# A sparse attention layer on one core: POOL waits for its last gather after every 12 software transfers

### Which function is being tuned?

```python
def _transformer_conv(x, adj, Wq, bq, Wk, bk, Wv, bv, Ws, bs, Wb):
    n = x.shape[0]
    q = (x @ Wq + bq).reshape(n, H, C)
    k = (x @ Wk + bk).reshape(n, H, C)
    v = (x @ Wv + bv).reshape(n, H, C)
    attn = jnp.einsum('nhc,mhc->hnm', q, k) / np.float32(np.sqrt(C))
    mask = adj == 0.0
    neg = jnp.where(mask[None], -jnp.inf, attn)
    m = jnp.max(neg, axis=-1, keepdims=True)
    all_inf = jnp.isneginf(m)
    e = jnp.where(mask[None], 0.0, jnp.exp(neg - jnp.where(all_inf, 0.0, m)))
    denom = jnp.sum(e, axis=-1, keepdims=True)
    alpha = e / jnp.where(denom == 0.0, 1.0, denom)
    out = jnp.einsum('hnm,mhc->hnc', alpha, v)
    out = jnp.transpose(out, (1, 2, 0)).reshape(n, C * H)
    x_r = x @ Ws + bs
    beta = jax.nn.sigmoid(jnp.concatenate([out, x_r, out - x_r], axis=-1) @ Wb)
    return beta * x_r + (1.0 - beta) * out

x = _layernorm(x + _transformer_conv(x, adj, ...), axis=-1)
```

### What was edited?

A counter is kept while the program is built. Before each gather, each store of rows and each group of scatters, it is asked whether the transfers since the last pause, with those to come, would be more than 12. If so, POOL first waits until the last gather that it issued has landed, and the counter starts again. Waits that POOL makes for other reasons do not start it again. By this plan there are 96 pauses. The transfers, their order and their sizes stay as they are.

```diff
+RUN = 12
...
+            begun = {"since": 0, "last": None}
+
+            def pause_after(n):
+                if begun["since"] + n > RUN and begun["last"] is not None:
+                    k, s = begun["last"]
+                    pool.wait_ge(gathered[k % FLIGHT], slots_landed(k) - 16 * (HELD[k] - 1 - s))
+                    begun["since"] = 0
+                begun["since"] += n
+
             def scatter_records(w):
+                pause_after(len(WINDOWS[w]))
                 pool.wait_ge(x_placed[w], 16)
...
             def store_rows(p):
                 r = p % RECS
+                pause_after(1)
                 pool.wait_ge(y_ready, p)
...
                     if s == plain(k):
                         col, n = FOLD_AT, P
+                    pause_after(1)
+                    begun["last"] = (k, s)
                     nc.gpsimd.indirect_dma_start(
```

### What did one profiled run look like?

The page is one execution under the profiler, slowest core; times in us unless marked ns, Lnnn a source line. Parts: engine busy times, 40 slices in busy tenths (PEclk is TensorE's granted clock), DMA queues, the critical chain, the costliest instruction groups (busy, mean ns, idle before and its releaser), DMA issues.

```text
span 2162.3 us, 20047 instructions
## 1 busy us (share of the span) xinstructions
PE 1168.8 (54%) x4636; PEld 692.0 (32%) x4696; DVE 1307.7 (60%) x3389; ACT 838.7 (39%) x1595; POOL 1175.2 (54%) x1711
## 2 busy tenths in 40 slices
PE   6204656457665554558546565664755653351464
PEld 5102333224343332334324333342322332240243
DVE  6648786645875486466727564567463846582366
ACT  2305242234643263343725462455443644130112
POOL 4543655456257656666555657456445444557271
PEclk9556676667766677676857766577676766565555
DMA  8828854547676466666847765677575655224230
GB/s 316 337 61 271 285 190 179 195 165 268 224 247 222 166 238 227 230 232 249 306 150 255 266 236 198 215 253 249 202 276 184 226 200 200 68 63 103 57 91 15
DMA packets 130037, 438.70 MB, mean 203 GB/s; under 512 B 26567, under 2 KB 61198, under 8 KB 97150
## 3 DMA queue, kind: packets, MB, share of 16 engines
q1 hardware_dynamic: 76510, 297.15, 37.4%
q0 software_dynamic: 52832, 136.07, 20.8%
q10 hardware_dynamic: 576, 4.19, 0.5%
HBM read 417.93 MB, written 19.44 MB: 202 GB/s over the span
## 4 chain that ended last, share of the span: by engine, by line
DVE 27%; issue 22%; another core or an unknown queue 17%; PE 12%; ACT 10%; DVEq 9%; ACTq 1%; DMA 1%; POOL 0%; SPq 0%; POOLq 0%
ACT s_mask L1009 5%; DVE s_raw L1234 4%; DVEq L1282 3%; DVE s_kv L1232 3%; DVE s_wtop L1281 3%; PE s_acc L987 3%; DVE s_kv L1258 2%; PE s_ps_w L815 2%; DVE s_top L1325 2%; ACT s_diag L1026 2%; PE s_ps_key L893 1%; DVEq L1429 1%; DVE s_d_max L1440 1%; DVEq L1331 1%
## 5 line engine op out<-in xcount | busy, mean ns | idle before, releaser
L785 POOL DMA_INDIRECT s_kv<-kv_rows,s_rec_in x1023 | 1025.5, 1002 | 794.5 <-issue 328.8
L815 PE MATMUL s_ps_w<-s_mask,s_bit_w 128*128 128x512 bf16 x1003 | 370.9, 513 | 333.8 <-ACT s_mask L1009 172.2
L1009 ACT ACTIVATE s_mask<-s_adj_in 128x2048 bf16<-128x2048 f32 x252 | 478.3, 1900 | 138.8 <-remote 88.0
L987 PE MATMUL s_acc<-s_kv,ident 128*128 128x128 f32 x2032 | 333.0, 331 | 185.5 <-issue 112.4
L987 PEld LDWEIGHTS s_acc<-s_kv,ident 128*128 128x128 f32 x2032 | 316.4, 244 | 215.2 <-issue 123.6
L815 PEld LDWEIGHTS s_ps_w<-s_mask,s_bit_w 128*128 128x128 bf16 x1008 | 108.8, 119 | 544.5 <-issue 285.4
L1036 ACT COPY s_xs<-s_ps_x 128x128 f32<-128x128 f32 x63 | 16.5, 262 | 377.7 <-remote 181.0
L1232 DVE TENSOR_TENSOR s_kv<-s_kv,s_ps_q 128x1536 f32<-128x1536 f32 (+15 forms) x76 | 147.2, 1936 | 16.7 <-DMA s_kv<-kv_rows,s_rec_in 9.2
L1234 DVE TENSOR_REDUCE s_raw<-s_kv 128x48 f32<-128x1536 f32 (+15 forms) x76 | 147.1, 1935 | 9.8 <-issue 4.5
L1258 DVE TENSOR_TENSOR s_kv<-s_kv,s_ps_q 128x1536 f32<-128x1536 f32 (+15 forms) x76 | 146.8, 1931 | 3.5 <-ACT s_ps_q L1048 0.9
L1440 DVE TENSOR_REDUCE s_d_max<-s_ps_key 128x1 f32<-128x1024 f32 x32 | 39.2, 1225 | 158.9 <-remote 119.2
(11 more groups left out here) (281 smaller groups left out, 1573.0 us busy)
## 6 DMA issues: line engine op xcount, KB each, us to landing
s_adj_in<-in_adj SPq DMA_DIRECT2D x248, 1024.0 KB
s_kv<-kv_rows,s_rec_in POOLq DMA_INDIRECT x1023
kv_rows<-s_kv SPq DMA_DIRECT2D x16, 512.0 KB, 7.6
s_rec_in<-node_records SPq DMA_DIRECT2D x55, 106.0 KB
s_kv<-in_x_cols SPq DMA_DIRECT2D x4, 1024.0 KB, 8.8
s_adj_in<-in_adj ACTq DMA_DIRECT2D x4, 1024.0 KB
s_d_in<-in_x_cols SPq DMA_DIRECT2D x8, 512.0 KB
s_d_v<-kv_rows SPq DMA_DIRECT2D x8, 512.0 KB
```

What stands on the lines that cost most here:

```text
L785: nc.gpsimd.indirect_dma_start(out=kv[0:n, START[k] + s], out_offset=None, in_=kv_dram[:, :], in_offset=bass.IndirectOffsetOnAxis(ap=rec_i ...
L815: last = nc.tensor.matmul(w[:], bit_w[:, slab], mask[:, k % 2, s * WORD:(s + 1) * WORD], start=False, stop=(slab == SLABS - 1))
L987: last = nc.tensor.matmul(acc[:, c * D:(c + 1) * D], ident[:], kv[:, START[k] + s, D:2 * D], start=(s == 0), stop=(s == plain(k) - 1))
L1009: nc.scalar.activation(mask[:, q % 2], adj_in[:, q % ADJ_RING], ACT.Sign, accum_out=edges[:, t, h:h + 1]).then_inc(masked, 1)
```

### How long did it take before?

| | |
|---|---|
| time, median of 3 | 2139.12 us (2135.24 to 2142.98) |
| span of the profiled execution | 2162.3 us |
| busy: PE, DVE, ACT, POOL | 1168.8, 1307.7, 838.7, 1175.2 us |
| gathers (L785, POOL) | 1023, 1002 ns each, 1025.5 us busy, 794.5 us idle before them |
| software DMA queue | 52832 packets, 136.07 MB, 20.8% of 16 engines' span |
| hardware DMA queue q1 | 76510 packets, 297.15 MB, 37.4% of 16 engines' span |
| chain that ended last | DVE 27%, issue 22%, another core or an unknown queue 17%, PE 12%, ACT 10%, DVEq 9%, POOL 0% |

### Did it help?

The edit saved 8.1% of the run time.

The changed kernel takes 1967.60 us (median of 4, 1957.04 to 1970.61), against 2140.12 us of the kernel before on the same chip (2135.24 to 2142.98): a ratio of 0.9192 with a 95% interval of 0.9148 to 0.9236, 172.5 us less. Ratios and their intervals are taken from each kernel's fast runs, those within 1.5% of its fastest one, and medians from all its runs. The plan has 97 pauses; the 96 named ahead of the prediction left out one that falls into the last six stores of rows.

A forecast was written before the change was run, and what follows sets the result against it. The prediction took engines held behind POOL's unbroken software transfers as the bound, the unnamed queue holding 17% of the chain. Stalls returned -130 us and exposed pauses cost +80 us: -50 us, from 2139 to 2089 us, range 2020 to 2165.

The forecast's parts named there:

- the engines stood behind POOL's runs: At VectorE, ScalarE and TensorE: completions or fetches stand behind POOL's software transfers until it leaves off; VectorE idles 261.6 us.
- half of VectorE's 261.6 us of unnamed waits would come back: At VectorE's waits for unnamed releases: runs capped at 12 transfers, 15.7 us, shorten stalls, giving -130 us, mostly on the path.
- the 96 pauses would cost POOL some 290 us: At POOL's 96 planned pauses: each costs about 3 to 4 us, some 290 us in all.
- 80 us of it would be exposed: At POOL: 210.2 us of waiting behind TensorE's sums pays for pauses; 80 us stays, mostly in first gathers after a record.
- The strongest other side: At the unnamed waits: adjacency loads set them, stalls stay, pauses add 80 us, about 2219 us; chance of slower 0.19.

### Why the prediction had the sign right and the size wrong

**The main cause.** A long unbroken run of POOL's software transfers holds back the completions of TensorE's and VectorE's work, and with them every engine that waits for one; a short stop of POOL lets them through. In a kernel with nothing but 40 gathers in a row and a relay of three engines, a round took 1.73 us up to the 21st gather and 3.7 us, up to 5.6 us, from there to the end, with the gap right behind TensorE's matmul. With a landing wait after every 12 gathers it stayed at 1.73 us. In the real kernel the 97 stops took VectorE's waits for an unnamed release from 261.6 to 36.9 us and the time from 2140.12 to 1967.60 us. A stop of 1.85 us filled with POOL's own tiny fills, with no wait for a landing, gave the same (1970.10 against 2157.98 us, ratio 0.9130); waits at the same places on gathers long landed gave nothing (ratio 0.9995).

**That the engines stood behind POOL's runs: right.** The prediction read it from VectorE resuming 3.6 us after a run's end, and left the mechanism open. It holds for completions: before, the matmul that turns a tile's rows ended at 1504.97 and the copy that waits for it began at 1526.67. VectorE's own were held too: 16 small steps with only its own drains between them took 24.2 us before and 8.0 us after, though in the small relay kernel VectorE's steps were not held, only TensorE's release. Instruction fetches, which the prediction also named, were not shown to take part. What in the chip holds the completions stays open.

**That half of VectorE's 261.6 us of unnamed waits would come back, 130 us: too small.** It was 261.6 - 36.9 = 224.7 us. The term took each stall as given and let it run on to the end of a run of 12. In the relay the slowing set in only after 21 gathers, and in the real kernel the gain is there with a bound of 18 (ratio 0.9291) and gone with 24 (0.9979). That speaks for pauses that prevent many stalls and not only shorten them; the stalls were not counted one by one. Nor do these waits give the time by themselves: with POOL's fills in place of the landing waits 152.8 us of them stayed, 108.8 us came back, and the gain was the same.

**That the 96 pauses would cost POOL some 290 us, about 3 us each: the right order, 83 us too low.** It waited 373.3 us for landings, 3.85 us for each of the 97 pauses.

**That 80 us of it would be exposed, since the waits for records and spots could not shrink: wrong in its mechanism, and the step that failed.** Those waits shrank with the hold, and so they look like the end of the held chain, as records come out of ScalarE's, TensorE's and VectorE's work on the adjacency. The wait for records fell from 154.7 to 8.5 us, that for TensorE's sums from 210.2 to 14.2 us, that for spots (69.3 us) away. Summed over POOL, which is busy for as long as before, the named and unnamed waits other than landings fell from 611.7 to 78.1 us and the idle time by issue from 365.9 to 327.3 us; with 373.3 us of new landing waits that is 373.3 - 533.6 - 38.6 = -198.9 us, the difference of the two spans (2162.3 to 1962.9 us). As POOL is always either busy or waiting, this sum has to come out so; what it shows is which waits paid. The prediction let only one of POOL's waits pay for the pauses, that for TensorE's sums; nearly all of them did, and of the pauses nothing was left exposed. With the fills, where no landing was waited for, the wait for records fell to 94.9 us and that for spots to 26.6 us.

**The sum and the range.** -130 + 80 = -50 us gave 2089 us, with a range of 2020 to 2165 us; the time was 1967.60 us, below it. Both terms erred to the same side: what the stops give back was sized at half, and the hold was priced at VectorE, where it showed, and not at POOL, which waited behind it. How the 121 us between forecast and time divide between the two can't be read from these runs, as the same waits stand behind both.

**The strongest other side, that the adjacency loads and not POOL's runs make the waits: wrong.** The loads are the same in the changed kernel (297.15 MB on their queue in both), and the waits went. The relay slowed with no other transfer on the chip, and 40 hardware transfers in a row at 228 GB/s left its round at 1.73 us.

**What bounds the kernel now.** POOL carries 34% of the chain and landings 13%; VectorE waits 224.3 us for gathers. With a pause after every 6 transfers the kernel took 2177.52 us (ratio 1.0198), 2.3 us for each further pause. Of the bounds tried, 12 is the best, with 18 not clearly apart from it.

### What carries over to other kernels?

Where several engines stand still together, behind waits whose releaser the profile can't name, and go on a few us after POOL's row of software transfers has ended, look at the length of the row, not at the DMA bandwidth: break it every 12 or so with a stop of about 2 us, and measure one bound below and one above, as here the gain ended abruptly (0.9291 at 18, 0.9979 at 24) and the stops beyond what was needed cost 2.3 us each. When a shared hold is taken away, price it at all the engines behind it: a wait of the engine that pays for the change may be the tail of the same hold. Here the stop could be a wait for the last transfer's landing or 1.85 us of small fills by POOL. Large fills are another matter: two of 128x2048 stopped VectorE for 4.31 us themselves.

### What did the runs show of the hardware?

- A long run of POOL's software transfers slows other engines far below the DMA engines' limit: at a DMA share of 0.33 the relay's round went from 1.73 to 5.6 us, while SyncE's transfers at a share of 0.73 left it alone. The page SBUF — State Buffer of the Trainium skill (Who interferes with whom) says that DMA never contends with a compute engine. For SyncE's transfers the relay agrees. Beside a long run of POOL's the engines were slowed all the same, and the measurement decides; whether contention or something else holds their completions is open.
- In the relay the slowing does not begin at once: 21 gathers passed at the quiet round's time, with and without 6 MB of hardware loads beside them, and it was over some 5 us after the last gather was issued (122.8 to 128.1). In the real kernel it came earlier in a run: with runs of 12, a matmul that ended between the eighth and the ninth transfer was released 7.55 us later.
- A fill of 128x2048 in SBUF by POOL takes 1.82 us, and a 128x128 operation of VectorE that met two of them took 4.31 us in place of 0.23 us.
